# Pass two of a cross-attention: the second pair's whole exponentials go to SBUF, and GpSimd adds them in one instruction

### What is the reference?

```python
def _L0_xattn_ref(x1, x2, Wq1, Wk1, Wv1, Wk2, Wv2, Wo, bo):
    ...
    q1 = split_heads(x1 @ Wq1, N1)
    k1 = split_heads(x1 @ Wk1, N1)
    v1 = split_heads(x1 @ Wv1, N1)
    k2 = split_heads(x2 @ Wk2, N2)
    v2 = split_heads(x2 @ Wv2, N2)
    k = jnp.concatenate([k1, k2], axis=1)
    v = jnp.concatenate([v1, v2], axis=1)
    sim = jnp.einsum('bihd,bjhd->bhij', q1.astype(jnp.float32), k.astype(jnp.float32)) * scale
    attn = jax.nn.softmax(sim, axis=-1)
    out = jnp.einsum('bhij,bjhd->bihd', attn, v)
    out = out.reshape(B, N1, h * d)
    return out @ Wo + bo
...
x = x + _L0_xattn_ref(_layernorm(x, axis=-1), ctx_1024, ...)
x = x + _L0_attn_ref(_layernorm(x, axis=-1), ...)
x = x + _L0_ffn_ref(_layernorm(x, axis=-1), ...)
```

### What does the change do?

The whole exponentials of a chunk's second pair are written to SBUF instead of back into PSUM. The low half of that pair is then the difference of two SBUF tiles. GpSimd alone sums the second pair, all 1024 columns in one instruction, waiting on the same semaphore count (`e_done`) as the subtraction; VectorE's 512-column addition goes. The second pair's PSUM banks are free once ScalarE has read them (`e_done`) and no longer after an addition (`s_free`). The rings of high and low halves have four slots instead of three, the loop is unrolled by six chunks, and the diagonal that spreads a head's inverse denominators is built by GpSimd instead of VectorE for all heads but the last. The high ring and the whole exponentials take over SBUF that pass one used.

```diff
+PROBS = 4
+UNROLL = 6
+LOOPED = 2
...
-            PHR = sb(first, "p_hi_ring", [P, 3, 2, N], F32R)
-            PLR = sb(first, "p_lo_ring", [P, 3, 2, N], F32R)
+            PLR = sb(first, "p_lo_ring", [P, PROBS, 2, N], F32R)
             DA = sb(first, "den_pairs", [P, 2, 2, N])
-            DP = sb(first, "den_last", [P, 2, N])
+            DP = sb(first, "den_last", [P, 2, 2, N])
...
+        PHR = PHL[:, 0:PROBS * 2 * N].rearrange("p (k y n) -> p k y n", k=PROBS, y=2)
+        EXP = PF[:].rearrange("p (k y) n -> p k y n", k=2)
...
+        def whole_probs(s):
+
+            return DP[:, s.h % 2] if s.is_chunk(0) else EXP[:, s.r % 2]
...
-            def cross_scores(h, g, j, r, turn):
-
-                pi = 2 * g + j
-                if not (isinstance(pi, int) and pi < 3):
-                    pe.wait_ge(s_free, pi - 2)
+            def cross_scores(s, j):
+
+                if not s.among_first(1) and not (s.among_first(2) and j == 0):
+                    if j:
+                        pe.wait_ge(s_free, s.number())
+                    else:
+                        pe.wait_ge(e_done, s.back(2).pair(2))
...
-            def cross_probs(g, j, r):
-
-                pi = 2 * g + j
-                k = pair_slot(g, j, r)
-                act.wait_ge(s_ready, pi + 1)
-                if not (isinstance(pi, int) and pi < 3):
-                    act.wait_ge(pv_pair, pi - 2)
-                if j == 0 and not (isinstance(g, int) and g < 2):
-                    act.wait_ge(den_last, g - 1)
-                nc.scalar.activation(PHR[:, k, :, :], SP[k][:], ACT.Exp, scale=SCALE_A).then_inc(e_hi, 1)
-                nc.scalar.activation(SP[k][:], SP[k][:], ACT.Exp, scale=SCALE_A).then_inc(e_done, 1)
+            def cross_probs(s, j):
+
+                k = s.slot(j)
+                bank = SP[s.bank(j)]
+                act.wait_ge(s_ready, s.pair(j + 1))
+                if not s.among_first(2):
+                    act.wait_ge(pv_pair, s.pair(j - 3))
+                nc.scalar.activation(PHR[:, k, :, :], bank[:], ACT.Exp, scale=SCALE_A)
+                if j == 0:
+                    nc.scalar.activation(bank[:], bank[:], ACT.Exp, scale=SCALE_A).then_inc(e_done, 1)
+                    return
+                if s.is_chunk(0):
+                    if s.h >= 2:
+                        act.wait_ge(den_sum, s.h - 1)
+                elif not s.among_first(3):
+                    act.wait_ge(den_last, s.back(2).added())
+                nc.scalar.activation(whole_probs(s), bank[:], ACT.Exp, scale=SCALE_A).then_inc(e_done, 1)
...
-                tt(PLR[:, k, :, :], SP[k][:], PHR[:, k, :, :], ALU.subtract).then_inc(pl_done, 1)
+                tt(PLR[:, k, :, :], whole_probs(s) if j else bank[:], PHR[:, k, :, :], ALU.subtract).then_inc(pl_done, 1)
+                if j:
                     return
...
-                if j == 0:
-                    tt(acc, acc, SP[k][:], ALU.add).then_inc(s_free, 1)
-                else:
-                    tt(acc[:, 0, :], acc[:, 0, :], SP[k][:, 0, :], ALU.add).then_inc(s_free, 1)
+                dve.wait_ge(s_free, s.number())
+                tt(acc, acc, bank[:], ALU.add).then_inc(s_free, 1)
...
-                pool.wait_ge(den_last, g)
-                gt(acc, acc, PHR[:, k, 1, :], ALU.add).then_inc(den_half, 1)
-                pool.wait_ge(den_half, half_count(h, g))
-                pool.wait_ge(pl_done, 2 * g + 2)
-                gt(acc, acc, PLR[:, k, 1, :], ALU.add).then_inc(den_last, 1)
+                acc = DP[:, s.h % 2]
+                pool.wait_ge(e_done, s.pair(2))
+                if s.is_chunk(1):
+                    pool.wait_ge(pl_done, s.pair(0))
+                if not s.among_first(2):
+                    pool.wait_ge(den_last, s.added(-1))
+                gt(acc, acc, whole_probs(s), ALU.add).then_inc(den_last, 1)
...
+            def spread_diagonal(h):
+
+                pool.wait_ge(fin_inv, h + 1)
+                if h:
+                    pool.wait_ge(fin_ready, h)
+                gt(RC[:].rearrange("p (t q) -> p t q", t=QT), idF[:].unsqueeze(1).to_broadcast([P, QT, P]),
+                   RL[:, h, :].unsqueeze(2).to_broadcast([P, QT, P]), ALU.mult).then_inc(fin_diag, 1)
```

More of the change, by code:

```diff
@@ L120, in build @@
             V = sb(first, "v_ring", [P, BODY, NT, 2 * DH], F32R)
+            TB2 = sb(first, "lat_hi_one", [P, CHUNK], F32R)
+            VB = sb(first, "lat_v_hi_one_lo", [P, NT, 3 * DH], F32R)
             with ExitStack() as project:
@@ L137, in build @@
             TB1 = sb(first, "lat_hi_lo", [P, CHUNK], F32R)
-            TB2 = sb(first, "lat_hi_one", [P, CHUNK], F32R)
-            VB = sb(first, "lat_v_hi_one_lo", [P, NT, 3 * DH], F32R)
         T1c = sb(st, "c_k_hi_lo", [P, H, CHUNK], F32R)
@@ L200, in build @@
         t_in, v_in = [sem(f"t_in{r}") for r in range(BODY)], [sem(f"v_in{r}") for r in range(BODY)]
-        s_ready, e_hi, e_done, pl_done = sem("s_ready"), sem("e_hi"), sem("e_done"), sem("pl_done")
+        s_ready, e_done, pl_done = sem("s_ready"), sem("e_done"), sem("pl_done")
         s_free, pv_pair, den_last = sem("s_free"), sem("pv_pair"), sem("den_last")
         ol_ready, o_out, den_sum = sem("ol_ready"), sem("o_out"), sem("den_sum")
-        den_half, ds_half = sem("den_half"), sem("ds_half")
+        ds_half = sem("ds_half")
         ln_mean, ln_var, ln_root = sem("ln_mean"), sem("ln_var"), sem("ln_root")
@@ L247, in build, with __init__, at, back @@
         final_add = sem("final_add")
-        LOOPED = 4
+        class Step:
+            def __init__(self, h, c, i=None):
+                self.h, self.c, self.i = (h, c, i) if c >= 0 else (h - 1, CHUNKS + c, i)
+                self.r = (CHUNKS * self.h + self.c) % UNROLL
+            def at(self, first, each):
+                return first if self.i is None else self.i * each + first
+            def back(self, n):
+                return Step(self.h, self.c - n, self.i)
+            def number(self, n=0):
+                return self.at(CHUNKS * self.h + self.c + n, UNROLL)
+            def chunk(self):
+                return self.at(self.c, UNROLL)
+            def pair(self, j):
+                return self.at(2 * (CHUNKS * self.h + self.c) + j, 2 * UNROLL)
+            def among_first(self, n):
+                return self.i is None and CHUNKS * self.h + self.c < n
+            def is_chunk(self, *numbers):
+                return self.i is None and self.c in numbers
+            def added(self, n=0):
+                return self.at((CHUNKS - 1) * self.h + self.c + n, UNROLL)
+            def bank(self, j):
+                return (2 * self.r + j) % 3
+            def slot(self, j):
+                return (2 * self.r + j) % PROBS
@@ L253, in first_chunks, with rows_of @@
+        def whole_probs(s):
+            return DP[:, s.h % 2] if s.is_chunk(0) else EXP[:, s.r % 2]
+        def rows_of(h):
+            return slice(h % 2 * DH, (h % 2 + 1) * DH)
         def first_chunks(h):
             return 2 if h else BODY
[L257 to L261, removed]
         def over_head(eng, step):
             for h in range(H):
-                for c in range(first_chunks(h)):
-                    step(h, c, pass_of(h, c), pass_of(h, c) % BODY)
-                g0 = pass_of(h, first_chunks(h))
+                first = first_chunks(h)
+                for c in range(first):
+                    step(Step(h, c))
@@ L269, in over_head @@
                 with eng.Fori(0, LOOPED) as i:
[L270 to L277, removed]
+                    for u in range(UNROLL):
+                        step(Step(h, first + u, i))
@@ L279, in build @@
+                for c in range(first + LOOPED * UNROLL, CHUNKS):
+                    step(Step(h, c))
         B_ORDER = (["max"] * 8 + ["row"] + ["max"] * 2 + ["row"] + ["max"] * 4 + ["row"] + ["max"] * 2 +
@@ L407, in _, with step @@
                 sp.wait_ge(v_out[p], (CHUNKS + 1) * 16)
-            def step(h, c, g, r):
-                if isinstance(g, int) and g < BODY:
+            def step(s):
+                if s.among_first(BODY):
                     return
[L412 to L415, removed]
+                sp.wait_ge(s_ready, s.pair(2 - 2 * BODY))
+                keys_load(s.h, s.chunk(), s.r % BODY)
+                sp.wait_ge(pv_pair, s.pair(2 - 2 * BODY))
+                values_load(s.h, s.chunk(), s.r % BODY)
                 for at, dst, src in LATER:
-                    if h == at[0] and is_chunk(c, at[1]):
+                    if s.is_chunk(at[1]) and s.h == at[0]:
                         sp.dma_start(dst, src).then_inc(later_in, 16)
@@ L564, in _, with turn @@
                     last.then_inc(mrow_ready, 1)
-            def cross_scores(h, g, j, r, turn):
-                pi = 2 * g + j
-                if not (isinstance(pi, int) and pi < 3):
-                    pe.wait_ge(s_free, pi - 2)
+            def turn(s):
+                return s.at((CHUNKS * s.h + s.c) // BODY, UNROLL // BODY)
```

(172 more changed lines are left out.)

### What does the profiler show before the change?

One profiled execution on the slowest core, in us unless ns is written; L12 is line 12 of the kernel. 1 busy time (PEld: TensorE's weight loads), 2 busy tenths in 40 slices (PEclk: granted clock), 3 DMA queues, 4 the chain that ended last, 5 costly groups with the idle time before them and its releaser, 6 DMA issues.

```text
span 1728.8 us, 24289 instructions
## 1 busy us (share of the span) xinstructions
PE 1676.2 (97%) x6924; PEld 1172.5 (68%) x6924; DVE 1290.1 (75%) x1440; ACT 912.3 (53%) x1126; POOL 618.5 (36%) x495
## 2 busy tenths in 40 slices
PE   7999999999998999999999999998999999999997
PEld 4777777777746777767777677565548678568686
DVE  4888888888877999999999999537674731467312
ACT  5222222222216999999999999436453433346332
POOL 3111111111103666665766666300160224521242
PEclk8999999999998999999999999989996999978899
DMA  5777777777563555455554555100221122120021
GB/s 197 192 181 189 182 191 183 186 188 188 151 179 110 181 169 180 161 180 184 158 180 158 167 171 157 34 4 1 87 82 48 54 93 74 57 73 1 30 99 43
DMA packets 162651, 222.24 MB, mean 129 GB/s; under 512 B 14560, under 2 KB 84576, under 8 KB 161824
## 3 DMA queue, kind: packets, MB, share of 16 engines
q1 hardware_dynamic: 162592, 221.48, 43.8%
HBM read 144.74 MB, written 72.35 MB: 126 GB/s over the span
## 4 chain that ended last, share of the span: by engine, by line
PE 87%; DVE 8%; issue 3%; ACT 2%; DMA 0%; DVEq 0%; ACTq 0%
PE banks L519 23%; PE banks L588 8%; PE banks L947 7%; PE banks L576 7%; PE banks L589 6%; PE banks L577 6%; PE banks L540 5%; PE banks L928 3%; PE banks L662 3%; PE banks L789 2%; DVE p_lo_ring L1325 1%; PE banks L808 1%; PE banks L490 1%; PE banks L483 1%; PE banks L838 1%
## 5 line engine op out<-in xcount | busy, mean ns | idle before, releaser
L1293 DVE TENSOR_REDUCE cross_max<-banks 128x1024 f32 (+1 forms) x272 | 323.1, 1220 | 74.3 <-PE banks L540 74.2
L1325 DVE TENSOR_TENSOR p_lo_ring<-banks,p_hi_ring 128x1024 fp32r<-128x1024 f32 x272 | 330.4, 1215 | 6.0 <-ACT banks L1035 5.4
L1034 ACT ACTIVATE p_hi_ring<-banks 128x1024 fp32r<-128x1024 f32 x272 | 279.2, 1026 | 42.0 <-PE banks L577 38.0
L1035 ACT ACTIVATE banks<-banks 128x1024 f32<-128x1024 f32 x272 | 277.8, 1021 | 0.0
L588 PE MATMUL banks<-p_hi_ring,v_ring 128*128 128x512 f32 x544 | 230.4, 423 | 5.9 <-DVE p_lo_ring L1325 5.8
L576 PE MATMUL banks<-q_hi_twice,k_ring 128*128 128x512 f32 x544 | 229.3, 422 | 1.6 <-issue 1.6
L1645 POOL TENSOR_TENSOR den_last<-den_last,p_lo_ring 128x512 f32<-128x512 f32 x128 | 166.0, 1297 | 155.9 <-DVE p_lo_ring L1325 155.3
L577 PE MATMUL banks<-q_lo_shift,k_one_ring 65*128 65x512 f32 x544 | 217.9, 401 | 0.0
L589 PE MATMUL banks<-p_lo_ring,v_ring 128*128 128x512 f32 x544 | 214.7, 395 | 0.0
L1617 POOL TENSOR_TENSOR ctx_lo<-probs,ctx_hi 128x512 fp32r<-128x512 f32 x64 | 82.4, 1290 | 348.6 <-ACT ctx_hi L968 348.6
L1642 POOL TENSOR_TENSOR den_last<-den_last,p_hi_ring 128x512 f32<-128x512 f32 x128 | 165.5, 1293 | 22.8 <-ACT p_hi_ring L1034 6.8
(11 more groups left out here) (240 smaller groups left out, 2982.7 us busy)
## 6 DMA issues: line engine op xcount, KB each, us to landing
k_kept<-probs_hi_lo SPq DMA_DIRECT2D x272, 128.0 KB, 2.3
v_kept<-out_acc SPq DMA_DIRECT2D x68, 512.0 KB, 3.4
k_ring<-k_kept SPq DMA_DIRECT2D x136, 256.0 KB, 3.0
v_ring<-v_kept SPq DMA_DIRECT2D x136, 256.0 KB, 2.7
k_one_ring<-k_kept SPq DMA_DIRECT2D x136, 128.0 KB, 3.2
ffn_ring<-wffn SPq DMA_DIRECT2D x22, 768.0 KB, 4.4
probs<-ctx_t SPq DMA_DIRECT2D x64, 256.0 KB, 4.0
w_qkv_then_out<-wqkv SPq DMA_DIRECT2D x2, 3072.0 KB, 10.9
```

Of the source, the lines that this page charges most:

```text
L1034: nc.scalar.activation(PHR[:, k, :, :], SP[k][:], ACT.Exp, scale=SCALE_A).then_inc(e_hi, 1)
L1035: nc.scalar.activation(SP[k][:], SP[k][:], ACT.Exp, scale=SCALE_A).then_inc(e_done, 1)
L1293: nc.vector.tensor_reduce(CMX[:, 2 * p:2 * p + 2, qt, at].rearrange("p h c -> p (h c)"), SP[maxima_bank(j)][:], AX_X, ALU.max).then_inc(ap ...
L1325: tt(PLR[:, k, :, :], SP[k][:], PHR[:, k, :, :], ALU.subtract).then_inc(pl_done, 1)
```

### What were the times without the change?

| | |
|---|---|
| median of 3 runs | 1715.43 us (1707.06 to 1722.41) |
| the profiled execution | 1730.58 us, span 1728.8 us, mean granted clock 0.961 |
| PE busy | 1676.2 us, 97% |
| DVE busy | 1290.1 us, 75% |
| ACT busy | 912.3 us, 53% |
| POOL busy | 618.5 us, 36% |
| pass two | first exponential starts at 532.7 us, the last rounded one at 1095.0 us |

### Did it help?

New time over old: 1.0654, so slower.

The changed kernel takes 1830.65 us (1825.56 to 1834.88) beside 1718.16 us of the kernel before: 1.0654 times as long, 95% interval 1.0611 to 1.0697, some 112 us slower. In the two profiled executions pass two alone grew by 107 us: from the first rounded exponential to the last one went from 562.3 us (532.7 to 1095.0) to 669.6 us (534.0 to 1203.6). These two executions as a whole differ by 95 us, since the layers behind pass two, whose work the change leaves alone, took 634 us in the one and 620 in the other, at a granted clock of 0.92 and 0.95. A chunk went from 4.15 to 4.95 us (distance between the starts of consecutive chunks' first exponentials, mean of all 135), and in the middle of a head from 4.00 to 4.95 us (the fifth to thirteenth distance of the last seven heads).

The account below looks back on a forecast made before the run. Prediction: a two-chunk loop through the held subtraction bounds pass two at 4.8 us a chunk against 4.04, 103 us over 136 chunks, taken as 80 since head-end work hides in waits; 1795 us, range 1710 to 1830.

Parts of the forecast that it names:

- VectorE's limit of 4.04 us a chunk: Pass two: VectorE, busy 99.90 of 100 us, sets 4.04 us a chunk; without its 512-column addition 3.4 us remain.
- the 3.78 forecast for ScalarE as the limit: Pass two, after VectorE's addition goes: ScalarE's four exponentials of 0.946 us would set the pace, 3.78 us a chunk.
- the subtraction would be held to the end of GpSimd's instruction: Second pair's subtraction, both operands in SBUF: stands nearly 2.4 us behind GpSimd's 1024-column addition, released by the same semaphore.
- the hold closes a loop over two chunks: Pass two: addition 2.40, subtraction 1.14, TensorE 2.0, exponentials 3.78, semaphores 0.3; 9.6 us, 4.8 a chunk.
- TensorE's leg: In the two-chunk loop: values of pair 1 and scores of the next pair, eight matmuls, 2.0 us.
- the loop costs 103 us: Pass two: 4.8 against 4.04 us a chunk, 0.76 x 136 = 103 us slower.
- work at the heads' ends: At the heads' ends, on VectorE's path: hides in the new waits, so 80 us is taken instead of 103.
- the time could also fall to 1680 us: Pass two, subtraction not held: ScalarE sets the pace, 35 us go; faster by over 1% had chance 0.2.

### Why the direction and the mechanism held, and the size did not

The main cause of the 112 us: the second pair's subtraction got both its operands in SBUF and the same starting signal as a GpSimd addition of 2.40 us. It stands until that addition is over, and takes 2.51 us in the mean instead of 1.22. With only the order of the two turned round, the kernel took 1707.67 us instead of 1830.65; with the order kept and the subtraction's first operand read from PSUM (a kernel that leaves out the right values, as the scores stand there), 1693.63 us.

**That VectorE's 512-column addition goes and VectorE's limit of 4.04 us a chunk falls away: right, but off the path.** With the order of subtraction and addition turned round, the chunk does fall to 3.85 us in the middle of a head, near the 3.78 forecast for ScalarE as the limit, and VectorE idles for a tenth of the time, waiting for ScalarE. The changed kernel, at 4.95, doesn't come to that limit.

**That the subtraction would be held to the end of GpSimd's instruction: right.** It was read from eight small diagonals in the profile before, 1268 ns beside GpSimd and 691 without it, one of them ending 0.55 us after GpSimd; all seven beside GpSimd ended so, within 0.01 us. After the change it is the rule: in 122 of 128 chunks the subtraction ended 1.08 to 1.09 us after the addition, and in the six where it started first, the addition was the one that stood. The Trainium skill, SBUF — State Buffer, section "SBUF: two separate sides", has VectorE and GpSimd share a port pair as "an exclusive lock, not a bandwidth split", which an instruction of either holds to its end, on VectorE's side also one with two SBUF inputs beside a GpSimd instruction that reads SBUF, as the additions here do. The traces agree: 1.22 us with one operand in PSUM, up to 3.31 with both in SBUF, and with the addition cut into two halves GpSimd stood as well, 2.27 us instead of 1.29.

**That the hold closes a loop over two chunks: right, with TensorE's leg mis-sized.** The subtraction releases a pair's values on TensorE, behind which the scores of a later chunk stand; these release that chunk's exponentials, and the last of them its addition. The loop had been summed to 9.6 us, 4.8 a chunk. It was measured in 56 chunks, eight from the middle of each of the last seven heads, from the end of the whole exponentials to the same point two chunks on. The mean is 9.88 us: GpSimd starts after 0.16; its addition takes 2.40; the subtraction ends 1.08 later (1.14 had been taken); from there to the next first-pair exponential 2.42; two pairs of exponentials 3.82 (3.78 had been taken). Of these the leg through TensorE was too small, set at 2.0 us for eight matmuls with 0.3 us for all semaphores of the loop. In 49 of the 56 it took 2.20 to 2.30 us, and the loop 9.70, so 4.85 a chunk. In the other seven it took 3.58 to 3.79 us, and the loop 11.15. Four of these seven lie in stretches with the clock at 1.2 GHz, where the eight matmuls start 0.43 us apart instead of 0.23; in the three others the eight matmuls stand in TensorE's order behind the late ones of the chunk before. The first two rows are from a leg at the low clock, the last two from one at the full clock:

```profile
926.91 0.63 PE L631 MATMUL banks<-p_lo_ring,v_ring 128*128 128x512 f32 x1
927.34 0.63 PE L630 MATMUL banks<-probs_hi_lo,v_ring 128*128 128x512 f32 x1
...
734.88 0.39 PE L631 MATMUL banks<-p_lo_ring,v_ring 128*128 128x512 f32 x1
735.11 0.39 PE L630 MATMUL banks<-probs_hi_lo,v_ring 128*128 128x512 f32 x1
```

**That the loop costs 103 us, 4.8 less 4.04 us for 136 chunks, and with some 23 off for work at the heads' ends 80: this is the step that failed.** Over the 135 distances between chunks, which went from 4.15 to 4.95 us, pass two lost 108 us. The 28 us more come from three terms, all missed to the same side:

- The loop at the full clock: 4.85 us a chunk and not 4.8, 7 us.
- What the sum put at nothing, a chunk longer than the loop at the full clock: 4.95 us and not 4.85, 13 us. Most of it goes with the clock, by an estimate from the profile after: the four heads in which a low stretch lies took 5.02 us a chunk, the four others 4.87, which makes some 10 us. That TensorE's new waits bring the clock down was not tested by a run of its own; in the profiles of the kernel before and of the three runs with an edit, where TensorE is busy for 93% of pass two or more, its clock stays at 1.00 from 546 us to the end of pass two.
- The heads' ends: before, they were worth 14 us above the 4.04 us a chunk (4.145 less 4.04, times 135), not 23: 8 us. That this work hides in the new waits holds nearly: in the four heads without a low stretch the mean of all chunks, 4.87, is hardly above the loop's 4.85.

So the measured 1830.65 us lie just above the range, which ended at 1830. The 4.04 us were misread besides: of the 99 ScalarE instructions in 100 us one copies a head's output, and 98 exponentials make 4.08 us a chunk.

**That the time could also fall to 1680 us, if nothing were held:** that is nearly what the hold takes away. Without it, by an operand in PSUM, the kernel took 1693.63 us.

### What carries over to other kernels?

When work moves to GpSimd, look at what VectorE does meanwhile: an instruction with two SBUF operands is not beside GpSimd's but behind it, and a long GpSimd instruction that starts "as soon as possible" may start just ahead of the one on the critical path. Then turn the order round (here 123 us less), or keep one operand in PSUM (137 us less, in a kernel that leaves out the right values); GpSimd's instruction cut in two shortens the wait but doesn't end it (74 us less). A held engine counts as busy: compare minimum and median of one line, and the ends of the two engines' instructions, before taking a share of 99% as work.

### What did the runs show of the hardware that had not been expected?

The hold works in both directions and changes hands at the end of an instruction: with the addition in two halves of 512 columns, VectorE got in between them, as forecast, though the second half waited for no semaphore of its own; not forecast was that the second half then stands, with 2.27 us in place of 1.29. A VectorE instruction that reads one operand from SBUF and writes its result there was not held at all: 1.22 us, wholly within a GpSimd addition of 2.42. And a hold between VectorE and GpSimd went along with a lower clock of a third engine: TensorE, which waited for the held subtraction and was busy for 84% of pass two, had a granted clock of 0.97 there, with eleven stretches at 1.2 GHz, and of 1.00 in the kernel before.
